# Modulation and input projections of an AdaLN transformer block: from two stages to one

## The chip, the cores and the metric

The kernel runs on one core of a Trainium2 chip. The metric is device time in microseconds (us) of one execution. Five engines work side by side, each on its own list of instructions, and meet only at semaphores: TensorE (PE, matrix products; its weight loads are shown apart as PEld), VectorE (DVE), ScalarE (ACT), GpSimd (POOL) and SyncE (SP), which here only issues transfers (DMA). ACT issues transfers too, between its own instructions.

## The reference, cut to what matters

```python
mod = (_silu(L0_c) @ L0_wmod).reshape(L0_c.shape[0], 6, 1, -1)      # c: 2 x 512, wmod: 512 x 3072
sa, ca, ga, sb, cb, gb = (mod[:, 0], ..., mod[:, 5])
ga = (2 * (ga >= 0) - 1) * jnp.maximum(jnp.abs(ga), 0.25)           # gb the same
h = _layernorm(x, axis=-1) * (1 + ca) + sa                          # x: 2 x 2048 x 512
x = x + ga * _L0_attn_ref(h, Wq, Wk, Wv, Wo)                        # q = h @ Wq.T, k = h @ Wk.T, v = h @ Wv.T, ...
h = _layernorm(x, axis=-1) * (1 + cb) + sb
x = x + gb * _L0_ffn_ref(h, ...)                                    # 8 experts, top 2
```

Everything is float32. `sa` and `ca` (first shift and scale) are wanted by the very first thing that is done to `x`; `ga`, `sb`, `cb` and `gb` only after the attention.

## The kernel before, in words

The program is a row of stages, with a barrier of all engines between two: modulation, projections, attention, mix and gate, routing, experts. The change touches the first two, which take the first 240 us or so.

**Modulation** (`modulation`, from L135). SP fetches `c`, then `wmod` as four slices of 128 rows (1536 KB each, L164), then what the next stage wants first: four blocks of `x`, the identity, the scales of q, the three weights, four more blocks of `x` (L1576 to L1582). PE multiplies silu(c) with the four slices (L224): six rows of 512 columns (tile `m_pm`), each a matmul with only two stationary columns, put by `tile_position` on four strips of the array, so that up to four of them share it at once. DVE makes six finished rows of them (`m_row`, L200 to L214). SP writes the rows to DRAM (`mod_dram`, L172) and reads each back as a copy on all 128 partitions (`rows_bc`, L176), first `SA` and `CA` and then the other four. The block ends when the first two are spread; the SP of the next stage waits for the others before it goes on to fetch `x`.

**Projections** (`projections`, from L233). The 4096 tokens are 32 blocks of 128; four blocks make a load, and there are eight loads, two in each pass of a loop (`Fori`). For a load DVE takes the statistics of its four blocks (L89 to L107), ending with the reciprocal deviation `p_rstd`. For a block it then runs two operations, `centre` (L121, subtracts the mean, multiplies with the row of 1 + ca) and `shift` (L126, multiplies with `p_rstd`, adds the row of sa), each 128x512. PE transposes the block in four pieces (L406, tile `p_tp`, two of these), ACT copies all four out in one operation (L341, tile `p_ht`). When a load is transposed, PE projects it in six items: four of q and one of k (L422) and one of v (L426), into four buffers `p_po`. For each of the first five items ACT takes a rounded copy (`p_hi`, L350), DVE what is left over (`p_lo`, L304), and ACT then issues two transfers of 256 KB to DRAM (L360, L365); v is copied into `v_all` (L371).

The order is written out by hand. PE goes item 0 of load s, transposes of block 0 of load s+1, item 1, transposes of block 1, and so on to item 3; items 4 and 5 follow with no transposes between. DVE does the statistics of load s+1 between the last `p_lo` of load s-1 and the first of load s, and then alternates the normalization of a block with a `p_lo`. ACT alternates `p_hi`, the two transfers and the copy of a transposed block.

A record of PE in the trace is half of a float32 matmul, so four matmuls of an item are eight records.

Of the kernel before, what the change touches and what calls it, by code (L numbers as in the profile page):

```python
# [7 lines left out]
F32 = mybir.dt.float32  # L8
# [20 lines left out]
SA, CA, GA, SB, CB, GB = range(6)  # L29
# [38 lines left out]
class LayerNorm:  # L68
# [66 lines left out]
def modulation(nc, c_t, wmod, mod_dram, rows_bc, fetch, rest_in):  # L135


    with ExitStack() as ctx:
        m = Mem(nc, ctx)
        ct = m.sb("m_ct", [P, C, B])  # L140
        th = m.sb("m_th", [P, C, B])
        act_c = m.sb("m_act", [P, C, B])
        w = m.sb("m_w", [P, C, 6 * DM])
        row = m.sb("m_row", [P, 6, DM])
        mag = m.sb("m_mag", [P, 2, DM])
        sgn = m.sb("m_sgn", [P, 2, DM])
        pm = m.ps("m_pm", [P, 6, DM])
        c_in = m.sem("c_in")
        w_in = [m.sem(f"w_in{k}") for k in range(C)]
        tanh_done = m.sem("tanh_done")  # L150
        silu_step = m.sem("silu_step")
        mod_done = m.sem("mod_done")
        row_step = m.sem("row_step")
        rows_done = m.sem("rows_done")
        mod_out = m.sem("mod_out")
        bc_in = m.sem("bc_in")

        with nc.Block() as block:

            @block.sync  # L160
            def _(sp):
                sp.dma_start(ct[:], c_t.rearrange("(k p) b -> p k b", p=P)).then_inc(c_in, 16)
                for k in range(C):
                    sp.dma_start(w[:, k, :], wmod[k * P:(k + 1) * P, :]).then_inc(w_in[k], 16)  # L164
                fetch(sp)

                def spread(rows, arrived):

                    sp.wait_ge(rows_done, rows[-1] + 1)
                    for v in rows:  # L170
                        q = 32 * (v % 4)
                        sp.dma_start(mod_dram[v], row[q:q + B, v, :]).then_inc(mod_out, 16)  # L172
                    sp.wait_ge(mod_out, (rows[-1] + 1) * 16)
                    for v in rows:
                        for b in range(B):
                            sp.dma_start(rows_bc[:, b, v, :], mod_dram[v, b, :].partition_broadcast(P)).then_inc(arrived, 16)  # L176


                spread((SA, CA), bc_in)
# [1491 lines left out]
```

## Time and profile before

| | us |
|---|---|
| median of 3 runs | 2206.84 |
| the three runs | 2206.88, 2206.84, 2202.53 |
| the profiled execution, own time | 2202.01 |
| its span in the trace | 2200.2 |
| end of the modulation's matmuls | 21.0 |
| first matmul of the projections | 52.3 |
| first transfer of the attention stage | 240.4 |

The trace starts at 0. The projections' matmuls fill the time from 52.3 us on; ahead of them lie 52 us in which PE does little. The rest of the span, from 240 us, belongs to stages that the change leaves as they are.

### The profile page before, as it was taken

How to read it: one execution, taken by the hardware profiler on the slowest of the kernel's cores; microseconds unless marked ns; L12 is line 12 of the kernel's file. 1: busy time of each engine (PE TensorE's matmuls, PEld its weight loads, DVE VectorE, ACT ScalarE, POOL GpSimd, SP SyncE). 2: the span in 40 equal slices, each digit the busy share in tenths (PEclk: the TensorE clock that was granted, in tenths of full speed). 3: DMA queues.
4: the chain of work that ended last, by engine and by line, in shares of the span. 5: the costliest groups of instructions: out<-in, count | busy, mean ns of one | idle time of the engine just before them, and what ended most of it. 6: DMA issues, size and time to landing. Idle time of an engine off the chain costs nothing. (4 is left out here: it accounts for less than half of the span.)

```text
span 2200.2 us, 49942 instructions
## 1 busy us (share of the span) xinstructions
PE 1936.1 (88%) x17520; PEld 1372.8 (62%) x17521; DVE 1518.8 (69%) x3313; ACT 1219.8 (55%) x2287; POOL 412.5 (19%) x556
## 2 busy tenths in 40 slices
PE   2999599999999999999999999779954999999996
PEld 0555378777777787877877778635542555555553
DVE  3554288888888888887888888657756555555554
ACT  1222288888888888888888888601115222222221
POOL 0000000000000000000000000000001566666664
PEclk7999699999999999999999999989955999999998
DMA  7453412111121211111212111066663344444454
GB/s 259 153 162 115 126 38 53 46 48 47 28 69 28 66 28 47 48 47 28 66 28 67 43 32 28 11 199 223 226 223 84 65 83 78 80 79 83 78 80 61
DMA packets 121529, 184.58 MB, mean 84 GB/s; under 512 B 20620, under 2 KB 72972, under 8 KB 118552
## 3 DMA queue, kind: packets, MB, share of 16 engines
q1 hardware_dynamic: 78072, 97.48, 15.9%
q0 software_dynamic: 22528, 46.75, 11.5%
q10 hardware_dynamic: 20736, 37.76, 4.8%
q8 instruction: 124, 2.03, 0.4%
q14 instruction: 69, 0.57, 0.1%
HBM read 116.63 MB, written 65.30 MB: 83 GB/s over the span
## 5 line engine op out<-in xcount | busy, mean ns | idle before, releaser
L669 ACT ACTIVATE a_xs<-a_xs,a_mn 128x1664 f32<-128x1664 f32 (+15 forms) x512 | 614.5, 1202 | 97.6 <-DVE a_mn L620 96.1
L746 PE MATMUL a_t<-a_idn,a_xs 128*128 128x128 f32 x4352 | 632.5, 277 | 14.5 <-ACT a_rt L691 9.9
L620 DVE CUSTOM_DVE_ANT_0 a_xs<-a_s,a_dist 128x1024 f32<-128x1024 f32 (+7 forms) x512 | 503.4, 987 | 188.8 <-PE a_s L721 185.9
L746 PEld LDWEIGHTS a_t<-a_idn,a_xs 128*128 128x128 f32 x4352 | 496.7, 141 | 126.7 <-issue 32.3
L721 PE MATMUL a_s<-a_kp,a_qp 128*128 128x512 f32 (+3 forms) x1280 | 448.4, 416 | 52.2 <-DVE a_mn L620 33.1
L685 ACT ACTIVATE a_pt<-a_t 128x512 f32<-128x512 f32 x704 | 398.3, 589 | 79.8 <-PE a_t L746 79.1
L630 DVE COPY a_pt<-a_t 128x512 f32<-128x512 f32 x384 | 264.0, 687 | 43.1 <-PE a_t L746 42.8
L758 PE MATMUL a_o<-a_pt,v_all 128*32 128x128 f32 x8704 | 290.7, 275 | 0.0
L586 POOL COPY a_recw<-a_rec 128x256 f32<-128x256 f32 x64 | 25.7, 402 | 1311.8 <-DVE a_rec L636 1311.8
L721 PEld LDWEIGHTS a_s<-a_kp,a_qp 128*128 128x128 f32 x1280 | 205.1, 192 | 79.6 <-DVE a_mn L620 59.9
L758 PEld LDWEIGHTS a_o<-a_pt,v_all 128*32 128x32 f32 x8704 | 221.9, 109 | 48.9 <-issue 37.1
L1371 PE MATMUL e_pz<-w,e_xtt 128*128 x576 | 193.9, 480 | 24.2 <-issue 23.9
L620 DVE CUSTOM_DVE_ANT_0 a_xs<-a_s,a_dist,a_mn 128x1024 f32<-128x1024 f32 (+7 forms) x256 | 207.1, 809 | 1.1 <-PE a_s L721 1.0
L1389 PE MATMUL e_py<-w,e_hzt 128*128 x432 | 197.2, 592 | 0.7 <-ACT e_hzt L1424 0.7
L1431 ACT ACTIVATE e_th<-e_z 128x352 f32<-128x352 f32 x72 | 35.7, 496 | 226.4 <-DVE e_z L1464 226.4
L1371 PEld LDWEIGHTS e_pz<-w,e_xtt 128*128 128x128 f32 x576 | 106.2, 194 | 88.1 <-issue 44.1
L880 PE MATMUL g_pp<-g_wo,g_ot 128*128 (+1 forms) x256 | 120.2, 618 | 29.9 <-DVE g_wo L924 23.6
L1528 POOL DMA_INDIRECT out<-e_ys,e_goal x72 | 117.8, 1636 | 93.0 <-POOL e_goal L1522 59.0
L1389 PEld LDWEIGHTS e_py<-w,e_hzt 128*128 128x128 f32 x432 | 82.0, 190 | 84.8 <-issue 69.8
L1510 POOL COPY e_where<-slot_token 128x1 uint32 (+1 forms) x72 | 66.6, 925 | 272.5 <-PEq L1349 272.5
L422 PE MATMUL p_po<-p_ht,p_wq 128*128 128x512 f32 x256 | 116.4, 600 | 0.8 <-ACT p_ht L341 0.8
L1482 DVE SCALAR_TENSOR_TENSOR e_part<-e_yb,e_weight,rows_bc 128x512 f32<-128x512 f32 x144 | 101.9, 748 | 15.8 <-DVE e_yb L1476 15.8
(145 smaller groups left out, 1724.7 us busy)
## 6 DMA issues: line engine op xcount, KB each, us to landing
a_qp<-q_dram SPq DMA_DIRECT2D x256, 128.0 KB, 3.2
p_xt<-x SPq DMA_DIRECT2D x32, 256.0 KB, 3.2
q_dram<-p_hi ACTq DMA_DIRECT2D x32, 256.0 KB, 2.5
q_dram<-p_lo ACTq DMA_DIRECT2D x32, 256.0 KB, 2.8
a_kp<-k_dram SPq DMA_DIRECT2D x32, 256.0 KB, 5.6
o_dram<-a_os POOLq DMA_DIRECT2D x128, 64.0 KB, 1.8
g_ot<-o_dram SPq DMA_DIRECT2D x32, 256.0 KB, 4.0
g_xt<-x SPq DMA_DIRECT2D x32, 256.0 KB, 2.8
```

The costliest lines, as they stand in the source:

```text
L422: last = nc.tensor.matmul(po[bank][:], w, ht[:, u, c, :], start=(c == 0), stop=(c == C - 1))
L620: nc.vector.tensor_tensor_reduce(out=xs[:, n % XR, r, row:row + b - a], in0=sp_ps[hs % 2][:, 0:b - a], in1=dst[:, off + a:off + b], scale= ...
L630: nc.vector.tensor_copy(pt[:, s % PR, :], bank(n, b)[:]).then_inc(copied["D"], 1)
L669: nc.scalar.activation(xs[:, n % XR, r, a:b], xs[:, n % XR, r, a:b], ACT.Exp, scale=-1.0, bias=mn[:, n % XR, r, 1 + small:2 + small], accu ...
L685: nc.scalar.activation(pt[:, s % PR, :], bank(n, b)[:], ACT.Copy).then_inc(copied["A"], 1)
L721: last = nc.tensor.matmul(sp_ps[hs % 2][:, c - a:e - a], qp[:, pair.load % 2, r, h // 2, qb % 2 * P:(qb % 2 + 1) * P], kp[:, pair.u % 2, c ...
L746: last = nc.tensor.transpose(bank(n, b)[:, r * P:(r + 1) * P], xs[:, n % XR, r, b * P:(b + 1) * P], idn[:])
L758: last = nc.tensor.matmul(op[r * D:(r + 1) * D, small, :], v_all[:, pair.batch * NB + c, pair.group * D:(pair.group + 1) * D], pt[:, s % P ...
L880: last = nc.tensor.matmul(pp[l % RP][:], ot[:, l % RO, g, :], w, start=(g == 0), stop=(g == G - 1))
L1371: last = nc.tensor.matmul(pz[l % 2][:, 0:HF], xtt[:, l % 2, c, :], w1[:, c, bass.ds(e * HF, HF)], start=(c == 0), stop=(c == C - 1))
L1389: last = nc.tensor.matmul(py[l % 2][:], hzt[:, l % 2, c * P:(c + 1) * P], w2[:, c, bass.ds(e * DM, DM)], start=(c == 0), stop=(c == len(HC ...
L1528: pool.indirect_dma_start(out, bass.IndirectOffsetOnAxis(ap=goal[:, l % RX:l % RX + 1], axis=0), ys[:, l % RY, :], None, bounds_check=(NT ...
```

## The change

The two stages become one function, `project_inputs`, with one block and no barrier inside. `wmod` is fetched in two parts: the two rows wanted first (512 KB per slice) behind the first four blocks of `x`, the other four rows after the weights and four further blocks. DVE no longer applies the rows `CA` and `SA`: one operation per block, `whiten`, subtracts the mean and multiplies with the reciprocal deviation. PE turns the two rows into columns, and ACT applies them per partition when it copies the transposes out, as four operations of 128x128 with a scale and a bias operand each, since each quarter of the features has columns of its own. The other four rows are computed on PE, DVE and SP behind load 0 (`side_rows`, `other_rows`). The loop over pairs of loads is written out.

```diff
+    def whiten(self, nc, out, src, j):
+        return nc.vector.tensor_scalar(out, src, self.mean[:, j, 0:1], self.rstd[:, j:j + 1], ALU.subtract, ALU.mult)
...
+            @block.sync
+            def _(sp):
+                def load(k):
+                    if k >= RX:
+                        sp.wait_ge(h_done, k - RX + 1)
+                    sp.dma_start(xt[:, k % RX, :], x[k * P:(k + 1) * P, :]).then_inc(x_in[k % RX], 16)
+                sp.dma_start(ct[:], c_t.rearrange("(k p) b -> p k b", p=P)).then_inc(c_in, 16)
+                for k in range(SUP):
+                    load(k)
+                sp.dma_start(idn[:], ident).then_inc(idn_in, 16)
+                for k in range(C):
+                    sp.dma_start(wm[:, k, 0:2 * DM], wmod[k * P:(k + 1) * P, 0:2 * DM]).then_inc(w_in[k], 16)
+                sp.dma_start(q_scale[:], q_scales).then_inc(weights_in, 16)
+                for weight, src in ((wq, wq_t), (wk, wk_t), (wv, wv_t)):
+                    sp.dma_start(weight[:], src.rearrange("(k p) n -> p k n", p=P)).then_inc(weights_in, 16)
+                for k in range(SUP, RX):
+                    load(k)
+                for k in range(C):
+                    sp.dma_start(wm[:, k, 2 * DM:], wmod[k * P:(k + 1) * P, 2 * DM:]).then_inc(rest_w_in[k], 16)
+                for k in range(RX, RX + SUP):
+                    load(k)
+                sp.wait_ge(rows_done, SIDE)
...
+            def _(dve):
...
+                def norm(k):
+                    if k >= RH:
+                        dve.wait_ge(tp_done, k - RH + 1)
+                    ln.whiten(nc, hn[:, k % RH, :], xt[:, k % RX, :], k % SUP).then_inc(h_done, 1)
+                def columns():
+                    for v in range(2):
+                        dve.wait_ge(first_done, v + 1)
+                        nc.vector.tensor_copy(first[0:B, v, :], pm[v][0:B, :]).then_inc(first_copied, 1)
+                    dve.wait_ge(turned, 1)
+                    for v in range(2):
+                        src = pm[0][:, v * C * B:(v + 1) * C * B].rearrange("p (c b) -> p c b", b=B)
+                        nc.vector.tensor_scalar(cols[:, v, :, :], src, float(v), None, ALU.add).then_inc(cols_done, 1)
...
+                statistics(0)
+                for j in range(SUP):
+                    norm(j)
+                columns()
+                for s in range(LOADS):
+                    if s + 1 < LOADS:
+                        statistics(s + 1)
+                    for item in range(PAIRS):
+                        if s + 1 < LOADS and item < SUP:
+                            norm((s + 1) * SUP + item)
+                        split(s, item)
+                    if s == 0:
+                        other_rows()
...
-                    nc.scalar.activation(ht[:, u, :, j * P:(j + 1) * P], tp[l % RT][:], ACT.Copy).then_inc(ht_done, 1)
+                    for c in range(C):
+                        last = nc.scalar.activation(ht[:, s % 2, c, j * P:(j + 1) * P], tp[k % RT][:, c, :], ACT.Identity,
+                                                    scale=cols[:, CA, c, b:b + 1], bias=cols[:, SA, c, b:b + 1])
+                    last.then_inc(ht_done, 1)
...
+                def first_rows():
+                    pe.wait_ge(silu_step, 2)
+                    for k in range(C):
+                        pe.wait_ge(w_in[k], 16)
+                        for v in range(2):
+                            last = nc.tensor.matmul(pm[v][0:B, :], act_c[:, k, :], wm[:, k, v * DM:(v + 1) * DM],
+                                                    start=(k == 0), stop=(k == C - 1))
...
+                def side_rows():
+                    for k in range(C):
+                        pe.wait_ge(rest_w_in[k], 16)
+                        for v in range(SIDE):
+                            q = 32 * v
+                            last = nc.tensor.matmul(pm[1][q:q + B, :], act_c[:, k, :], wm[:, k, (2 + v) * DM:(3 + v) * DM],
+                                                    start=(k == 0), stop=(k == C - 1), tile_position=(0, q))
+                    last.then_inc(side_done, 1)
```

On **PE** at the start of the program, before (L224 modulation, L406 transposes, L422 item 0 of q; a row ending in x24 stands for 24 matmuls):

```order
2 L224 MATMUL m_pm<-m_w,m_act 2x512 x24
3 L158 UNCONDITIONAL_BRANCH
4 L395 UNCONDITIONAL_BRANCH
5 L406 MATMUL p_tp<-p_idn,p_hn 128x128 x16
6 L444 UNCONDITIONAL_BRANCH
7 L444 ISA
8 L414 ISA
9 L422 MATMUL p_po<-p_ht,p_wq 128x512 x4
10 L402 REGISTER_ALU
```

The same place now, down to the first item (L370 transposes, L378 the two rows, L385 rows to columns, L410 an item):

```order
1 L363 UNCONDITIONAL_BRANCH
2 L370 MATMUL p_tp<-p_idn,p_hn 128x128 x8
3 L378 MATMUL m_pm<-m_w,m_act 2x512 x8
4 L385 MATMUL m_pm<-p_idn,m_first 128x2 x8
5 L370 MATMUL p_tp<-p_idn,p_hn 128x128 x8
6 L410 MATMUL p_po<-p_ht,p_wq 128x512 x4
```

The modulation's 24 matmuls ahead of all transposes have become 8, which stand behind the transposes of the first two blocks; the other 16 stand behind load 0.

On **DVE** between load 0 and load 1, now. Before, the statistics (there L89 to L107) followed the last `p_lo` directly:

```order
31 L290 SCALAR_TENSOR_TENSOR p_lo<-p_po,p_hi 128x512
32 L275 TENSOR_SCALAR m_sgn<-m_pm 2x512
33 L278 SCALAR_TENSOR_TENSOR m_mag<-m_sgn,m_pm 2x512
34 L281 TENSOR_SCALAR m_mag<-m_mag 2x512
35 L283 SCALAR_TENSOR_TENSOR m_row<-m_sgn,m_mag 2x512
36 L270 COPY m_row<-m_pm 2x512
37 L272 TENSOR_SCALAR m_row<-m_pm 2x512
38 L275 TENSOR_SCALAR m_sgn<-m_pm 2x512
39 L278 SCALAR_TENSOR_TENSOR m_mag<-m_sgn,m_pm 2x512
40 L281 TENSOR_SCALAR m_mag<-m_mag 2x512
41 L283 SCALAR_TENSOR_TENSOR m_row<-m_sgn,m_mag 2x512
42 L90 BN_STATS p_stats<-p_xt 128x6 x4
```

Ten operations, which wait for PE's `side_rows`, have come between the last `p_lo` of load 0 and the statistics of load 2, the blocks of which PE transposes during load 1.

On **ACT** in one item, before:

```order
13 L350 ACTIVATE p_hi<-p_po,p_q_scale 128x512
14 L352 ISA
15 L354 REGISTER_ALU
16 L360 ISA
17 L360 REGISTER_ALU
18 L360 DMA q_dram<-p_hi 128x512
19 L360 ISA
20 L360 DMA q_dram<-p_lo 128x512
21 L337 ISA
22 L340 REGISTER_ALU
23 L341 ACTIVATE p_ht<-p_tp 128x4x128
```

And now, from the statistics' root (L118) on:

```order
6 L118 ACTIVATE p_std<-p_var 128x4
7 L332 ACTIVATE p_hi<-p_po,p_q_scale 128x512
8 L339 DMA q_dram<-p_hi 128x512
9 L339 DMA q_dram<-p_lo 128x512
10 L321 ACTIVATE p_ht<-p_tp,m_cols 128x128 x4
```

One operation for a transposed block has become four, and the register instructions of the loop are gone.

## Rows read from the trace of the kernel before

**Rows 1.** The page, busy time of each engine (share of the span), instructions.
```profile
PE 1936.1 (88%) x17520; PEld 1372.8 (62%) x17521; DVE 1518.8 (69%) x3313; ACT 1219.8 (55%) x2287; POOL 412.5 (19%) x556
```

**Rows 2.** Windows: start:end, length, busy per engine (instructions), granted clock, DMA share, GB/s.
```profile
52.30:76.52 24.22, 24.22 (x88) 13.47 (x89) 13.22 (x28) 5.94 (x10) 0.00 (x0) 0.93 0.45 146
76.52:100.02 23.50, 22.71 (x90) 12.65 (x89) 13.26 (x28) 6.54 (x11) 0.00 (x0) 1.00 0.49 159
217.50:238.52 21.02, 20.38 (x72) 10.86 (x70) 3.69 (x5) 4.22 (x7) 0.00 (x0) 1.00 0.35 127
```

**Rows 3.** Timeline to the first projection: start, length, what [idle before it, releaser].
```profile
8.20 3.37 PE L224 MATMUL m_pm<-m_w,m_act 128*2 128x512 f32 x12 [8.20 <-DMA m_w<-wmod]
...
19.11 1.89 PE L224 MATMUL m_pm<-m_w,m_act 128*2 128x512 f32 x12 [1.78 <-DMA m_w<-wmod]
...
21.60 0.69 DVE L206 TENSOR_SCALAR m_sgn<-m_pm 2x512 f32<-2x512 f32 x1
...
27.53 0.68 DVE L214 SCALAR_TENSOR_TENSOR m_row<-m_sgn,m_mag 2x512 f32<-2x512 f32 x1
...
35.14 3.68 SPq L176 DMA_DIRECT2D rows_bc<-mod_dram  x8
39.98 2.47 DVE L89 BATCH_NORM_STATS2 p_stats<-p_xt 128x6 f32<-128x512 f32 x4 [11.78 <-PEq L65]
...
44.26 0.16 DVE L107 TENSOR_TENSOR p_rstd<-p_new,p_inv 128x4 f32<-128x4 f32 x1
...
46.10 1.09 PE L406 MATMUL p_tp<-p_idn,p_hn 128*128 128x128 f32 x4 [25.10 <-DVE p_hn L126]
...
52.30 5.32 PE L422 MATMUL p_po<-p_ht,p_wq 128*128 128x512 f32 x8 [0.78 <-ACT p_ht L341]
```

**Rows 4.** Windows of the start, columns as in rows 2; the clock is third from last.
```profile
21.00:46.00 25.00, 0.00 (x0) 0.00 (x0) 12.23 (x28) 1.49 (x2) 0.00 (x0) 0.58 0.71 230
46.00:52.30 6.30, 4.43 (x16) 2.87 (x17) 6.19 (x11) 2.39 (x4) 0.00 (x0) 0.50 0.57 166
...
54.00:56.00 2.00, 2.00 (x4) 0.86 (x3) 1.30 (x5) 0.00 (x0) 0.00 (x0) 0.60 0.01 4
```

**Rows 5.** Timeline from load 0 into load 1, PE and DVE.
```profile
74.47 2.46 DVE L89 BATCH_NORM_STATS2 p_stats<-p_xt 128x6 f32<-128x512 f32 x4
...
76.52 3.60 PE L422 MATMUL p_po<-p_ht,p_wq 128*128 128x512 f32 x8
...
78.74 0.16 DVE L107 TENSOR_TENSOR p_rstd<-p_new,p_inv 128x4 f32<-128x4 f32 x1
...
80.10 0.75 DVE L126 SCALAR_TENSOR_TENSOR p_hn<-p_hn,p_rstd,rows_bc 128x512 f32<-128x512 f32 x1
...
80.91 0.66 PE L406 MATMUL p_tp<-p_idn,p_hn 128*128 128x128 f32 x4 [0.79 <-DVE p_hn L126]
```

**Rows 6.** Timeline of PE and ACT around one item of load 1.
```profile
85.27 3.60 PE L422 MATMUL p_po<-p_ht,p_wq 128*128 128x512 f32 x8
...
88.91 0.69 ACT L350 ACTIVATE p_hi<-p_po,p_q_scale 128x512 fp32r<-128x512 f32 x1 [0.61 <-PE p_po L422]
...
89.14 3.60 PE L422 MATMUL p_po<-p_ht,p_wq 128*128 128x512 f32 x8
...
91.50 0.60 ACT L341 ACTIVATE p_ht<-p_tp 128x512 f32<-128x512 f32 x1 [1.90 <-issue]
```

**Rows 7.** Groups by form (count | busy, mean ns), whole span.
```profile
L350 ACT ACTIVATE p_hi<-p_po,p_q_scale 128x512 fp32r<-128x512 f32 x32 | 22.0, 687 | 46.4 <-PE p_po L422 46.4
L350 ACT ACTIVATE p_hi<-p_po 128x512 fp32r<-128x512 f32 x8 | 4.8, 599 | 7.6 <-PE p_po L422 7.6
L1163 ACT ACTIVATE r_signs<-r_picked,r_between 128x128 f32<-128x128 f32 x72 | 25.5, 372 | 32.0 <-PE r_picked L1143 32.0
L212 DVE TENSOR_SCALAR m_mag<-m_mag 2x512 f32<-2x512 f32 x2 | 0.8, 418 | 0.1
```

**Rows 8.** Timeline of ACT inside the attention, two copies back to back.
```profile
1127.60 1.06 ACT L685 ACTIVATE a_pt<-a_t 128x512 f32<-128x512 f32 x2
```

More of the change, by code:

```diff
@@ L28 @@
 QSCALE = -1.0 / float(np.sqrt(D))
-SA, CA, GA, SB, CB, GB = range(6)
+SA, CA = range(2)
+GA, SB, CB, GB = range(4)
 E, HF = 8, 352
@@ L132, in row_of, with project_inputs @@
     return rows_bc[:, bass.ds(n // 2, 1), v, :].rearrange("p o n -> p (o n)")
-def modulation(nc, c_t, wmod, mod_dram, rows_bc, fetch, rest_in):
+def project_inputs(nc, x, c_t, wmod, mod_dram, wq_t, wk_t, wv_t, ident, q_scales, rows_bc, v_all, q_dram, k_dram):
+    RX, RH, RT, RO, RS = 8, 4, 2, 4, 2
+    LOADS = NT // SUP
+    ITEMS = G + 2
+    PAIRS = G + 1
+    SIDE = 4
     with ExitStack() as ctx:
         m = Mem(nc, ctx)
+        ln = LayerNorm(m, "p", SUP)
         ct = m.sb("m_ct", [P, C, B])
@@ L142, in modulation @@
         act_c = m.sb("m_act", [P, C, B])
-        w = m.sb("m_w", [P, C, 6 * DM])
-        row = m.sb("m_row", [P, 6, DM])
+        wm = m.sb("m_w", [P, C, 6 * DM])
+        first = m.sb("m_first", [P, 2, DM])
+        cols = m.sb("m_cols", [P, 2, C, B])
+        row = m.sb("m_row", [P, SIDE, DM])
         mag = m.sb("m_mag", [P, 2, DM])
         sgn = m.sb("m_sgn", [P, 2, DM])
-        pm = m.ps("m_pm", [P, 6, DM])
-        c_in = m.sem("c_in")
-        w_in = [m.sem(f"w_in{k}") for k in range(C)]
@@ L307, in split @@
                                                    op1=ALU.subtract).then_inc(lo_done, 1)
-                def body(n, more):
-                    for u in range(2):
-                        ahead = u == 0 or more
-                        after = (n, 1) if u == 0 else (n + 1, 0)
-                        if ahead:
-                            statistics(*after)
-                        for item in range(PAIRS):
-                            if ahead and item < SUP:
-                                norm(after[0], after[1] * SUP + item)
-                            split(n, u, item)
@@ L368, in values @@
-                def values(n, u):
-                    bank = (u * ITEMS + G + 1) % RO
-                    act.wait_ge(out_done, 2 * ITEMS + (n * 2 + u + 1) * ITEMS)
-                    nc.scalar.activation(v_all[:, bass.ds(n * BODY + u * SUP, SUP), :],
-                                         po[bank][:].rearrange("p (j c) -> p j c", c=P), ACT.Copy).then_inc(v_done, 1)
-                def body(n, more):
-                    for u in range(2):
-                        ahead = u == 0 or more
-                        after = (n, SUP) if u == 0 else (n + 1, 0)
-                        if ahead:
-                            ln.root(nc, act, n * 2 + u + 1)
-                        for item in range(PAIRS):
-                            high(n, u, item)
-                            if ahead and item < SUP:
-                                transposed(after[0], after[1] + item)
-                        values(n, u)
@@ new lines, in _ @@
+                ln.root(nc, act, 0)
+                act.wait_ge(weights_in, 4 * 16)
+                act.wait_ge(cols_done, 2)
+                for j in range(SUP):
+                    transposed(j)
+                for s in range(LOADS):
+                    if s + 1 < LOADS:
+                        ln.root(nc, act, s + 1)
+                    for item in range(PAIRS):
+                        high(s, item)
+                        if s + 1 < LOADS and item < SUP:
+                            transposed((s + 1) * SUP + item)
+                    values(s)
```

327 lines of the change are left out of this document (134 added, 193 removed).

## The prediction

> **What bounds the kernel now.** I read four views. The page's first section says that PE is busy for 88% of the span, more than any other engine [rows 1]; but that is an average over stages, so the second view is the windows, one for each load of the projections. There PE works 22.71 of 23.50 us in a load that has a next one to transpose, and nearly always in the last load [rows 2]. The 0.79 us that are missing are one wait in the load, ahead of the first transposes, for DVE's normalized block [rows 5]; the same wait stands in loads 1 to 5, and about half of it in load 6. So inside the projections only PE's work counts, and a faster DVE is worth at most that wait. The third view is the timeline of the start. The first projection begins at 52.30 us. Ahead of it PE's last modulation matmul ends at 21.0, DVE makes rows until 28.2, SP's spread of them keeps the barrier shut until about 40, and DVE's statistics, though their `x` had been fetched long before, begin at 39.98 [rows 3]. That stretch is a serial chain in which nobody is busy, and it is where the change works. The fourth view is ACT within one item: how much room is there for what is moved onto it?
>
> **The start.** I rebuild the chain to the first item from the rows. The last three slices of `wmod` (1536 KB each) let PE begin at steps that average (19.11 - 8.20) / 3 = 3.64 us [rows 3], so 0.42 KB per ns. Now 1024 KB of `x`, 64 KB of identity and 4 x 512 KB come first. Measured from the first slice's arrival at 8.2 us with 1536 KB, the last `x` is there at 8.2 - 512/422 = 7.0 us and the last small slice at 8.2 + 1600/422 = 12.0 us. DVE ends the fourth statistics some 0.6 us after the last block, 7.6. From the end of the statistics (39.98 + 2.47) to the end of `p_rstd` (44.42) it was 1.97 us [rows 3], so 9.6. One `whiten` is a tensor-scalar operation from SBUF to SBUF; the nearest row is 418 ns for 512 columns [rows 7], though with constants instead of per-partition operands, and the 750 ns of `shift` [rows 5] is the other bound. I take 418: 10.05. PE then transposes two blocks at 1.09 us each [rows 3]: 12.3, when all slices are there. The two first rows stand on the same columns of the array and can't share it. Before, six rows on four strips needed two turns per slice, 3.37 us for the first slice and 1.89 for the last [rows 3]. Two rows on one strip are two turns again: 3.4 + 3 x 1.8 = 8.8, to 21.1. Packing is lost and nothing is gained in PE's time for a third of the rows. The second copy out (0.7), eight small matmuls that turn rows to columns (no row; between 0.3 and the 2.2 of eight full transposes, I take 1.0), and two small DVE operations with their handovers (0.5) lead to 23.4. ACT copies four blocks, 1.5 us each (next part), to 29.5. First item at 29.6 instead of 52.3: **22.7 us gained**. Bounds: 26 if the two rows run at the higher clock and the turn is cheap, 17 if they stay at the lower one.
>
> **ACT.** One operation of 597 ns for a block becomes four of 128x128 with two per-partition operands. A 128x128 operation out of PSUM with one such operand takes 372 ns [rows 7] (it also accumulates). A second operand costs 687 - 599 = 88 ns, by the two forms of `p_hi` [rows 7]. Two copies back to back take 1.06 us [rows 8] where one takes 0.60 [rows 6], so neighbours overlap by 0.14. Four pieces: 4 x 0.46 - 3 x 0.14 = 1.4; with a little for the handover I take **1.5 us**, 0.9 more than the 0.60 of now; bounds 0.6 (pieces cost by column alone) and 1.84 (no overlap). The chain of ACT within an item, from the start of `p_hi` to the end of the copy, is 92.10 - 88.91 = 3.19 us [rows 6], and becomes 4.1. PE's item with a block's transposes takes 89.14 - 85.27 = 3.9 us [rows 6]. So ACT falls behind by 0.2 us per item and by 0.9 over the four; the two items without transposes let it catch up, and PE, with four `p_po` and two `p_tp`, does not feel it inside a load. It shows at one place: the last `p_hi`, and with it the last `p_lo` and the statistics behind it on DVE, come 0.9 later. The Trainium skill, "ScalarE: Activation LUTs", section "What ACT_TABLE_LOAD costs", speaks against the cut into pieces: a fixed 186 ns per operation, about 93 for each per-partition operand, neighbours overlapping by 93. As an estimate from that page a block costs 1.64 us, ACT falls behind by 0.36 per item, and the sum below would come out 2.5 us worse. The row with one operand is 372 ns where the page would have 386, so the trace agrees on that much; no row has two operands at this size.
>
> **Steady loads.** In load 1 the statistics start at 74.47, `p_rstd` ends at 78.90 and `shift` at 80.85, and PE starts the transposes at 80.91 after 0.79 of idleness [rows 5]. With one `whiten` right behind `p_rstd` the end is 79.3, 1.5 us earlier, less the 0.9 that ACT is late: 0.6 earlier. The wait shrinks from 0.8 to 0.2, in loads 2 to 5, and goes in load 6: **2.8 us gained**, bounds 0 and 3.6.
>
> **The other rows, between load 0 and load 1.** PE: four slices with four rows on four strips, one turn each, half of 1.89: 4 x 0.93 = **3.7 us lost**. All four now write different partitions of one `m_pm` buffer, where before each row had its own; no row shows that, and if they took turns it would be 14.9. DVE: the ten operations wait for all of it, and took 21.60 to 28.21, 6.6 us, before [rows 3]. Behind them are queued the statistics of load 2 (4.4 us to the end of `p_rstd` [rows 5]) and one `whiten`, 11.5 us from the end of PE's side rows. PE has one item, 3.6 us by its row [rows 5], and then waits for that block: 7.9 us, where it waited 0.8 before, **7.1 us lost**. ACT stands too, since its root for load 2 waits on DVE ahead of the next `p_hi`. PE then starts cold. The rows for what this costs: the granted clock was 0.58 on average from 21 to 46, where PE stood still, 0.50 from 46 to 52.3, which is the lower of its two levels (1.2 GHz), and 0.60 from 54 to 56, in the first item [rows 4]; so it falls in an idle time and comes back only some way into the work; load 0 took 24.22 us without a gap where a full load has 22.71 of work [rows 2]. **1.5 us lost**, 0 if the clock stays up. SP is past its waits by then: the row DMAs come before blocks 12 and up, which DVE wants only at the end of load 1.
>
> **The sum.** -22.7 - 2.8 + 3.7 + 7.1 + 1.5 = -13.2 us. Load 0 itself, at the lower clock at first as before, the last load, the barrier to the attention and all later stages stay; the smaller `rows_bc` is read there with operations of the same size. Against the profiled execution (2202.0) that is 2188.8. The three runs of before lie at 2202.5 and twice at 2206.9, so against the median it is 2193.6. I say 2191, between the two, 0.7% under the median.
>
> **Rivals.** *First rows at the low clock* (15%). Before, the rate nearly doubled from the first slice to the later ones [rows 3], while between 46 and 52.3 PE worked 4.43 of 6.30 us and the clock stayed at 0.50 [rows 4]. Which of the two the new start is like, no row says. At the lower clock the rows take 4 x 3.4, 4.9 us more: -8, 2194 to 2199. Against it: matmuls of the same form had the higher rate before. *Smaller side* (13%): the clock survives the gap, the pieces on ACT are near their lower bound, and the turn is short. -17 to -20, 2182 to 2189. *Side rows in turns* (6%): 11.2 us more on PE, -2, no change that can be told. *ACT becomes the pace, and it is slower* (5%). Place: the four pieces in each item. If a block costs c, ACT falls behind by 2.6 + c - 3.9 per item, four times per load, and PE's wait in each of loads 2 to 6 grows by what exceeds the 0.9 of above. The gain is gone from c = 2.15 us, 0.54 per piece, on; at 0.6 per piece ACT is 4.5 late, which costs 3.6 x 5 = 18 us: +5, 2207 to 2212. Against it: 372 ns with one operand and 88 for another. *The change doesn't do what it says* (3%): if the `x` ahead of the small slices, or a queue of SP, delay these by 10 us, nothing else hides it, and -3 is left, 2199 to 2204. The written-out loop, with more instructions to fetch, could eat as much; no row prices it.
>
> **Chances.** The forecast has 58%, with 2185 to 2198 as its own range. A measurement of this kernel tells about 0.2% (4.4 us) from no change. Faster: forecast, low clock, smaller side, 85% after a little off for a low clock together with a dear ACT; same 9%: side rows in turns and part of the third rival; slower 6%. The range 2180 to 2200 takes in the first three cases on either basis.
>
> **What would show it.** In the changed trace: the first item at 29 to 31 us; the two first rows from about 12 to 21, their first slice at half the rate of the last; four pieces on ACT at about 0.46 us each, starts 0.35 apart; the steady load near 22.9 us with a wait of 0.2 ahead of its first transposes; between load 0 and load 1 3.7 us of side matmuls, and in load 1 one wait of PE of 8 us with the clock at 0.5 behind it. I am wrong if the first item is past 36, if steady loads are longer than 23.5, or if the stages past the projections move.

## The result and the profile after

The changed kernel takes 2192.9 us (median of 4 runs, 2191.66 to 2194.06) against 2206.26 for the kernel before. The ratio is 0.9943, with a 95% interval of 0.9926 to 0.9960: 0.6% faster, 13.4 us by the medians. Timed again, with more executions, it was 2189.26 against 2204.06, ratio 0.9936 (0.9922 to 0.9949), 14.8 us by the medians. Forecast were 2191 and 13.2 us. One slow execution of the kernel before, 3082.7 us at a granted clock of 0.585, is left out of the ratio of the last experiment.

I go through the trace in the order of the prediction's sum. First the page of the changed kernel, its span and the busy time of each engine, against [rows 1]:

```profile
span 2192.3 us, 49479 instructions
...
PE 1943.4 (89%) x17528; PEld 1376.6 (63%) x17529; DVE 1489.8 (68%) x3283; ACT 1247.0 (57%) x2383; POOL 413.5 (19%) x556
```

PE is busy for slightly longer than before, ACT 27 us longer, DVE 29 us shorter. None of these sums says anything of the time; PE's waits do.

The timeline of the start, against [rows 3] (start, length, engine, line, operation, what it waited for):

```profile
9.23 1.92 DVE L127 TENSOR_SCALAR p_hn<-p_xt,p_mean,p_rstd 128x512 f32<-128x512 f32 x4
...
9.92 1.94 PE L370 MATMUL p_tp<-p_idn,p_hn 128*128 128x128 f32 x8 [9.92 <-DVE p_hn L127]
11.79 8.77 PE L378 MATMUL m_pm<-m_w,m_act 128*2 128x512 f32 x16
...
21.33 0.66 PE L385 MATMUL m_pm<-p_idn,m_first 2*128 2x2 f32 x8 [0.77 <-DVE m_first L259]
...
22.35 5.71 ACT L321 ACTIVATE p_ht<-p_tp,m_cols 128x128 f32<-128x128 f32 x16 [14.16 <-DVE m_cols L263]
...
28.20 5.75 PE L410 MATMUL p_po<-p_ht,p_wq 128*128 128x512 f32 x8 [1.85 <-ACT p_ht L321]
```

The two first rows took 8.77 us where 8.8 were worked out, the turn of rows into columns 0.66 where 1.0 was, and the four blocks' sixteen pieces on ACT 5.71 where 6.1 were. The first item starts at 28.20 instead of 52.30.

The 8.77 us are not all at one rate. The records of the two rows start some 0.86 us apart up to 15.2 us and 0.43 apart from 15.7 on. These are the spacings that the weight loads of an item have at a granted clock of 0.50 (70.12 to 70.97) and of 1.00. The column of the granted clock reads 1.00 for this whole stretch, so it doesn't show the change, and the spacing has to be read instead. In the six traces with both rows on one strip the rows take 7.93 to 9.00 us.

Between load 0 and load 1, and into load 2, PE's timeline reads as follows; [rows 5] has the same place before:

```profile
49.27 3.73 PE L414 MATMUL p_po<-p_wv,p_ht 128*128 128x128 f32 x32
52.94 3.62 PE L394 MATMUL m_pm<-m_w,m_act 128*2 128x512 f32 x32
56.48 3.70 PE L410 MATMUL p_po<-p_ht,p_wq 128*128 128x512 f32 x8
68.36 1.11 PE L370 MATMUL p_tp<-p_idn,p_hn 128*128 128x128 f32 x4 [8.17 <-DVE p_hn L127]
69.27 5.63 PE L410 MATMUL p_po<-p_ht,p_wq 128*128 128x512 f32 x8
...
93.36 0.60 PE L370 MATMUL p_tp<-p_idn,p_hn 128*128 128x128 f32 x4
```

The side rows take 3.6 us on PE (so four rows in one bank do share the array), then PE stands for 8.17 us for DVE's block, and the next item takes 5.63 us instead of 3.60. At 93.36, in load 2, the first transposes start without a wait. DVE's own rows show what was in the way at 56 to 68 us:

```profile
56.62 0.68 DVE L275 TENSOR_SCALAR m_sgn<-m_pm 2x512 f32<-2x512 f32 x1 [5.41 <-PE m_pm L394]
...
62.55 0.69 DVE L283 SCALAR_TENSOR_TENSOR m_row<-m_sgn,m_mag 2x512 f32<-2x512 f32 x1
63.27 2.47 DVE L90 BATCH_NORM_STATS2 p_stats<-p_xt 128x6 f32<-128x512 f32 x4
...
67.76 0.55 DVE L127 TENSOR_SCALAR p_hn<-p_xt,p_mean,p_rstd 128x512 f32<-128x512 f32 x1
```

The windows of load 0, load 1, load 2 and the last load (start:end, length, busy per engine, granted clock third from last), against [rows 2], and of two stretches inside load 1:

```profile
28.20:52.94 24.74, 24.74 (x89) 13.58 (x89) 6.42 (x14) 8.94 (x21) 0.00 (x0) 0.92 0.37 136
56.48:89.92 33.44, 25.27 (x92) 13.90 (x89) 17.62 (x37) 9.41 (x22) 0.00 (x0) 0.85 0.58 199
89.92:112.42 22.50, 22.50 (x91) 12.73 (x89) 9.59 (x24) 9.91 (x23) 0.00 (x0) 1.00 0.52 167
...
202.41:223.45 21.04, 20.90 (x74) 11.14 (x72) 3.70 (x5) 4.05 (x7) 0.00 (x0) 1.00 0.36 132
...
60.00:68.00 8.00, 0.18 (x1) 0.00 (x0) 7.21 (x20) 0.78 (x2) 0.00 (x0) 0.69 0.15 45
68.00:72.00 4.00, 3.64 (x8) 2.09 (x9) 1.51 (x3) 1.51 (x4) 0.00 (x0) 0.50 0.95 278
```

A load now takes 22.50 us with PE busy for all of it, where it took 23.50. In PE's idle time of load 1 the granted clock fell to 0.50, the lower of its two levels, and 68 to 72 us ran at 0.50.

Term by term:

| | forecast, us | measured, us |
|---|---|---|
| start of the first item | -22.7 | -24.1 (52.30 to 28.20) |
| load 0 | 0 | +0.5 (24.22 to 24.74) |
| side matmuls | +3.7 | +3.5 (52.94 to 56.48) |
| load 1, wait and clock | +8.6 | +9.9 (23.50 to 33.44) |
| loads 2 to 6 | -2.8 | -4.5 (116.96 to 112.49) |
| sum | -13.2 | -14.7 |

The first transfer of the attention stage starts at 225.6 instead of 240.4 us, 14.8 earlier, which agrees. But the two first spans differ by 7.9 us only (2200.2 and 2192.3). Of the other 6.9 us, 4.7 are in the mix-and-gate stage: from its first weight transfer to the start of the last write of its normalized rows it took 196.6 us before and 201.3 after, with the same instructions. Some 0.5 us are in the attention stage and 1.7 in what follows the mix-and-gate stage. The first experiment asks whether the 4.7 us belong to the change.

### The profile page after: what moved, and what is told of

Its sections match the earlier page's. It is cut to its first block and busy times, and to the rows that moved or that the text cites. A ratio compares the mean times of both kernels' runs of the same rounds, so it can differ in the third digit from the quotient of the medians.

```text
span 2192.3 us, 49479 instructions
## 1 busy us (share of the span) xinstructions
PE 1943.4 (89%) x17528; PEld 1376.6 (63%) x17529; DVE 1489.8 (68%) x3283; ACT 1247.0 (57%) x2383; POOL 413.5 (19%) x556
## 5 line engine op out<-in xcount | busy, mean ns | idle before, releaser
L1358 PE MATMUL e_pz<-w,e_xtt 128*128 x576 | 192.0, 477 | 24.3 <-issue 24.1
L410 PE MATMUL p_po<-p_ht,p_wq 128*128 128x512 f32 x256 | 118.9, 611 | 1.9 <-ACT p_ht L321 1.9
```

The lines of the kernel that those rows point to most:

```text
L410: last = nc.tensor.matmul(po[bank][:], w, ht[:, s % 2, c, :], start=(c == 0), stop=(c == C - 1))
L1358: last = nc.tensor.matmul(pz[l % 2][:, 0:HF], xtt[:, l % 2, c, :], w1[:, c, bass.ds(e * HF, HF)], start=(c == 0), stop=(c == C - 1))
```

## The experiments

### Both kernels again: `look_before`, `look_after`

> The kernel before, once more, for its trace. In the first trace the mix-and-gate stage (from its first weight transfer to the last write of its normalized rows) took 196.6 us (1430.0 to 1626.6). Theory A: the 5 us by which that stage was longer in the changed kernel (201.3) come and go between executions, since the stage hangs on transfers; then this trace may show anything from 196 to 202. Theory B: they belong to the change; then this trace shows 196 to 197 again.

> The changed kernel once more, timed closer. Projections end near 223 us again (223.3 and 237.9 in the two first traces), as nothing in them hangs on chance. Theory A: ratio near 0.9935, 14.6 us over the whole, with the mix-and-gate stage anywhere between 196 and 202 us. Theory B: that stage stays at 201 and the ratio is 0.996 to 0.997, as 10 us.

The tiles' views give, for each trace, the first and last start of an operation (count, shortest/median/longest ns, first and last start). The first fence is the second trace of the kernel before, the second that of the changed kernel:

```profile
L841 SPq DMA_DIRECT2D g_wo<-wo_t x1: 395/395/395, 1430.4 to 1430.4; - x1
...
L1004 ACTq DMA_DIRECT2D h_dram<-g_hn x32: 386/387/1822, 1472.3 to 1631.4; - x32
```
```profile
L828 SPq DMA_DIRECT2D g_wo<-wo_t x1: 400/400/400, 1416.5 to 1416.5; - x1
...
L991 ACTq DMA_DIRECT2D h_dram<-g_hn x32: 385/387/1782, 1456.5 to 1615.8; - x32
```

The stage took 201.0 us in the kernel before this time and 199.3 in the changed one. Over the eleven traces of all kernels here it lies between 195.8 and 201.3, and the experts between 491.8 and 497.7, while the attention stage is 1189.3 to 1190.7 every time. So the kernel before alone shows 4.4 of the 4.7 us, from 196.6 to 201.0; theory B has fallen. The experts are taken here from the first gather of their rows to the start of their last write. The second pair of spans differs by 18.7 us (2204.5 and 2185.8) where the first differs by 7.9, and both pairs have their attention start 14.8 us apart. The gain is that of the projections, and one pair of spans can't be read for it.

The second pair also shows how sure the first two terms of the table are. There the first item moves from 51.98 to 28.99, 23.0 us, and load 0 goes from 25.23 to 24.69, because the first item of the kernel before took 6.34 us instead of 5.32. Start and load 0 together give 23.6 us in the first pair and 23.5 in the second; how they divide changes from execution to execution.

### The side rows where DVE has room: `rows_late`

```diff
-                    if s == 0:
+                    if s == LOADS - 2:
                         other_rows()
...
-                    if s == 0:
+                    if s == LOADS - 2:
                         side_rows()
...
+                for k in range(RX + SUP, NT):
+                    load(k)
                 sp.wait_ge(rows_done, SIDE)
```

> The side rows (16 matmuls on TensorE, ten operations on VectorE, then their spread) move from behind load 0 to behind load 6, where VectorE has no statistics and no further blocks to normalize; nothing else changes. My theory: PE's 8 us of idleness in load 1 are the ten operations and the statistics queued behind them. Then that wait goes altogether (0 to 0.3 us), the 5.6 us item behind it runs at full clock again, load 1 takes 22.5 us instead of 33.4 with the side rows, and the last load grows by the 3.6 us of side matmuls alone, the spread hidden under it: 9 to 10 us faster than the changed kernel, 23 to 25 us faster than before. Rival: the wait is one for the blocks 8 to 11 of x or for the clock, then load 1 keeps 5 us or more of it. Second rival: the spread of the rows now ends past the projections, then the attention starts some us late and the gain is 5 or less.

Besides the two places, SP now fetches the blocks of `x` from 12 on before it waits for the rows; the changed kernel fetched them behind the spread. The expectation left this edit out.

Ratio to before 0.9896 (0.9879 to 0.9912), median 2181.42, 7.8 us below the changed kernel where 9 to 10 were expected. PE's waits inside the projections are gone: from the first item at 27.56, load 0 ends at 51.81, load 1's transposes start at 55.24 without a wait and the item behind them takes 3.60. PE's last matmul ends at 211.8. That confirms the queue on DVE as the cause of the 8 us, and of the clock behind it; blocks 8 to 11 of `x`, which are fetched at the same place of SP's list as before, were not the reason. The second rival is partly right: the attention starts at 217.65, 5.9 us behind PE instead of 2.3 in the changed kernel. But the spread was not late: its last transfer was issued at 204.1, and SP had them all at 212.4. ACT's timeline shows why:

```profile
199.40 0.69 ACT L333 ACTIVATE p_hi<-p_po,p_q_scale 128x512 fp32r<-128x512 f32 x1 [4.20 <-issue]
...
201.87 0.69 ACT L333 ACTIVATE p_hi<-p_po,p_q_scale 128x512 fp32r<-128x512 f32 x1 [1.79 <-DMA q_dram<-p_lo]
203.43 0.33 ACTq L340 DMA_DIRECT2D q_dram<-p_hi  x1
203.79 0.96 ACTq L340 DMA_DIRECT2D q_dram<-p_lo  x1
209.30 0.69 ACT L333 ACTIVATE p_hi<-p_po,p_q_scale 128x512 fp32r<-128x512 f32 x1 [6.74 <-DMA q_dram<-p_lo]
```

ACT stood 6.74 us for a transfer that must free the buffer of `p_hi`. It was behind before that: the ten operations still stand ahead of the first `p_lo` of the last load on DVE, which starts at 197.57, 2.4 us after its `p_hi` had ended, and ACT, which issues both transfers behind it, stood 4.20 us ahead of the next `p_hi`. The view of transfers from 199 to 212 us (count, size, median us from issue to landing) has them behind the spread, eight copies of 256 KB:

```profile
rows_bc<-mod_dram SPq DMA_DIRECT2D x8, 256.0 KB, 7.0
q_dram<-p_lo ACTq DMA_DIRECT2D x4, 256.0 KB, 5.4
q_dram<-p_hi ACTq DMA_DIRECT2D x3, 256.0 KB, 5.8
```

On the page of the changed kernel the same two land in 2.9 and 2.5 us, and in the same stretch of `woven`, below, where no spread runs beside them, in 2.8 and 2.4.

### The two first rows on two strips: `late_strips`

```diff
-                            last = nc.tensor.matmul(pm[v][0:B, :], act_c[:, k, :], wm[:, k, v * DM:(v + 1) * DM],
-                                                    start=(k == 0), stop=(k == C - 1))
+                            last = nc.tensor.matmul(pm[v][32 * v:32 * v + B, :], act_c[:, k, :],
+                                                    wm[:, k, v * DM:(v + 1) * DM], start=(k == 0), stop=(k == C - 1),
+                                                    tile_position=(0, 32 * v))
...
-                        nc.vector.tensor_copy(first[0:B, v, :], pm[v][0:B, :]).then_inc(first_copied, 1)
+                        nc.vector.tensor_copy(first[0:B, v, :], pm[v][32 * v:32 * v + B, :]).then_inc(first_copied, 1)
```

> As rows_late, and the two first rows are put on two strips of the array (columns 0 and 32), so that they can share it. My theory: in the changed kernel each slice takes two turns, 8.8 us in all, because both rows stand on one strip. On two strips it is one turn per slice, so the first rows end about 4 us earlier and the first item of projections starts at 24 instead of 28.2: 4 us faster than rows_late. Rival: the slices' arrival (12 us for the last by my estimate) sets the end, or the lower clock doubles the turns that are left; then it is 2 us or less.

```profile
11.84 4.12 PE L379 MATMUL m_pm<-m_w,m_act 128*2 128x512 f32 x16
...
24.31 6.50 PE L412 MATMUL p_po<-p_ht,p_wq 128*128 128x512 f32 x8 [1.71 <-ACT p_ht L322]
```

The rows take 4.12 us instead of 8.77 (7.97 in `rows_late`), and the first item starts at 24.31, 3.3 us before that of `rows_late`. The slices had arrived. How long the slow part at the start lasts differs between executions; the two traces below with the same start have 5.31 and 4.65 us for the rows and the first item at 25.48 and 25.70. The weight loads compare both kernels in the fast part, the changed kernel first and then `late_strips`. One strip takes a record every 0.43 us, two strips take two:

```profile
16.10 0.09 PEld L378 LDWEIGHTS m_pm<-m_w,m_act 128*2 128x2 f32 x1 [0.34 <-issue]
16.53 0.09 PEld L378 LDWEIGHTS m_pm<-m_w,m_act 128*2 128x2 f32 x1 [0.34 <-issue]
```
```profile
14.08 0.09 PEld L379 LDWEIGHTS m_pm<-m_w,m_act 128*2 128x2 f32 x2 [0.34 <-issue]
14.51 0.09 PEld L379 LDWEIGHTS m_pm<-m_w,m_act 128*2 128x2 f32 x2 [0.34 <-issue]
```

But the first item takes 6.50 us instead of 5.35, at a granted clock of 0.50 from 20 to 28 us. So 2.1 us are left at PE's last matmul (209.7 against 211.8). Median 2178.2, ratio 0.9890 (0.9872 to 0.9908); the intervals of this and the last overlap, so the 2 us rest on the traces. PE's last matmul in the two traces below, 209.6 and 209.4, agrees. Expected were 4 us.

### How many pieces on ACT: `one_piece` and `eight_pieces`

The lines that are replaced are the same; first one piece, then eight:

```diff
-                    for c in range(C):
-                        last = nc.scalar.activation(ht[:, s % 2, c, j * P:(j + 1) * P], tp[k % RT][:, c, :], ACT.Identity,
-                                                    scale=cols[:, CA, c, b:b + 1], bias=cols[:, SA, c, b:b + 1])
+                    last = nc.scalar.activation(ht[:, s % 2, :, j * P:(j + 1) * P], tp[k % RT][:], ACT.Identity,
+                                                scale=cols[:, CA, 0, b:b + 1], bias=cols[:, SA, 0, b:b + 1])
```
```diff
                     for c in range(C):
-                        last = nc.scalar.activation(ht[:, s % 2, c, j * P:(j + 1) * P], tp[k % RT][:, c, :], ACT.Identity,
-                                                    scale=cols[:, CA, c, b:b + 1], bias=cols[:, SA, c, b:b + 1])
+                        for h in range(2):
+                            last = nc.scalar.activation(ht[:, s % 2, c, j * P + h * 64:j * P + h * 64 + 64],
+                                                        tp[k % RT][:, c, h * 64:h * 64 + 64], ACT.Identity,
+                                                        scale=cols[:, CA, c, b:b + 1], bias=cols[:, SA, c, b:b + 1])
```

> ScalarE copies a transposed block in one operation of 128x512 with one scale and one bias per partition, as if all four quarters of the features had the columns of the first (that part of the modulation is changed). My theory, from the changed kernel's trace: in a steady load ScalarE's chain just fits into PE's item of 3.87 us with four pieces, so one piece brings nothing there, 22.5 us per load as before; it brings 0.8 us per block where PE stands waiting for the first four blocks, so the first item starts at 25 instead of 28.2 to 29.0, 3 us. Rival: four pieces cost something in each load, then loads get shorter than 22.5.

> ScalarE copies a transposed block in eight operations of 128x64. By the starts of the four pieces (0.35 us apart) a block should take 7 x 0.30 + 0.40 = 2.5 us instead of 1.51. My theory: the chain per item grows from 3.84 to 4.8 us, 0.95 over PE's item, four times, less 0.3 of room: PE waits 3.5 us ahead of the first transposes of loads 2 to 6, a load takes 26 us, and with 4 us at the start the projections end near 245, later than in the kernel before. Rival: ScalarE's lag is taken up by the buffers and the two items without transposes, then loads stay at 22.5 and only the start is 4 us later.

Each has one timed execution, the traced one: 2182.16 and 2211.05 us; the kernel before had a median of 2202.88 beside them. With one piece the first item starts at 26.14, some 2.5 us earlier than with four (28.20 and 29.0 in two traces), and a steady load is 22.50 us all the same (87.42 to 109.92). So four pieces cost nothing in a steady load, and the changed kernel gives up about 2 to 3 us for them at its start. With eight, the groups by form and PE's timeline in loads 2 and 3 read:

```profile
L322 ACT ACTIVATE p_ht<-p_tp,m_cols 128x64 f32<-128x64 f32 x256 | 79.0, 425 | 69.1 <-DVE p_lo L290 31.1 <-PE p_tp L372 18.5 <-DVE m_cols L263 13.5
```
```profile
92.64 3.60 PE L412 MATMUL p_po<-p_ht,p_wq 128*128 128x512 f32 x8
98.33 0.65 PE L372 MATMUL p_tp<-p_idn,p_hn 128*128 128x128 f32 x4 [2.10 <-DVE p_hn L127]
98.82 5.30 PE L412 MATMUL p_po<-p_ht,p_wq 128*128 128x512 f32 x8
...
119.14 3.60 PE L412 MATMUL p_po<-p_ht,p_wq 128*128 128x512 f32 x8
125.12 0.66 PE L372 MATMUL p_tp<-p_idn,p_hn 128*128 128x128 f32 x4 [2.37 <-DVE p_hn L127]
```

A block takes 2.48 us on ACT (2.5 expected), PE waits 2.1 to 2.4 us in loads 2 to 6 (3.5 expected; why it is less was not followed up), loads take 24.8 to 26.8 us, and the attention starts at 245.5, 5.1 us later than in the kernel before. So the slower rival of the prediction is real, with its place and its mechanism; four pieces are just on this side of it. The long loads, 26.5 and 26.8 us, have an item of 5.3 us behind the wait, the first of them at a granted clock of 0.66 (98.3 to 102 us); behind the next wait, of 2.37 us, the clock stayed at 1.00 and the load took 24.8. Of the five waits three were followed by the lower clock.

### One operation or two on DVE: `two_ops`

```diff
-                    ln.whiten(nc, hn[:, k % RH, :], xt[:, k % RX, :], k % SUP).then_inc(h_done, 1)
+                    ln.centre(nc, hn[:, k % RH, :], xt[:, k % RX, :], k % SUP, ones[:]).then_inc(mid_done, 1)
+                    dve.wait_ge(mid_done, k + 1)
+                    ln.shift(nc, hn[:, k % RH, :], k % SUP, zeros[:]).then_inc(h_done, 1)
```

> The one whiten operation is replaced by two of the form that the kernel before has, with a tile of ones and a tile of zeros in the place of the rows; all else as in the changed kernel. My theory: the block is normalized 1.0 us later (two times 0.75 for 0.55), there is 0.3 us of room, so PE waits 0.7 us ahead of the first transposes of loads 2 to 6, as in the kernel before, 23.2 us per load, 3.5 us over five loads, and 1 us more in load 1. Rival: the wait went because the registers of the loop went, then the loads stay at 22.5.

```profile
93.53 0.75 DVE L122 SCALAR_TENSOR_TENSOR p_hn<-p_xt,p_mean,p_ones 128x512 f32<-128x512 f32 x1
94.31 0.75 DVE L128 SCALAR_TENSOR_TENSOR p_hn<-p_hn,p_rstd,p_zeros 128x512 f32<-128x512 f32 x1
...
95.12 0.66 PE L376 MATMUL p_tp<-p_idn,p_hn 128*128 128x128 f32 x4 [0.39 <-DVE p_hn L128]
```

The one timed execution took 2190.01 us. The wait is back at 0.33 to 0.39 us in four of the five loads (1.14 in one), and such a load takes 23.05 us (95.12 to 118.17), 0.55 more than with one operation. Before it was 23.50. So of the 1.0 us that a load lost, about half came from one operation instead of two. The other half is left for what else differs; the written-out loop with its fewer register instructions on DVE and ACT is my guess, and no run tries it. The load with the wait of 1.14 took 23.86, so that over all five loads 3.6 of the 4.5 us came back, 0.7 per load as expected; why that one load is longer was not found.

### The spread out of the way: `side_ahead` and `woven`

Both stand on `late_strips`. In `side_ahead` TensorE's side rows go behind load 5, and the ten operations stay behind load 6:

```diff
-                    if s == LOADS - 2:
+                    if s == LOADS - 3:
                         side_rows()
```

In `woven` TensorE's side rows are behind load 0 as in the changed kernel; `other_rows` yields behind each of its operations, and SP issues one broadcast per block:

```diff
                         split(s, item)
-                    if s == LOADS - 2:
-                        other_rows()
+                        if s and item < SUP:
+                            next(steps, None)
...
+                for k in range(24, NT):
+                    load(k)
+                    v, b = divmod(k - 24, B)
+                    sp.dma_start(rows_bc[:, b, v, :], mod_dram[v, b, :].partition_broadcast(P)).then_inc(rest_in, 16)
```

> As late_strips, but PE computes the side rows behind load 5 instead of load 6, so that VectorE can begin the ten operations at once behind load 6 and the spread starts 5 us earlier. In rows_late the spread of 2 MB held up a transfer of projections, and ScalarE stood 6.7 us for it at 202.6 to 209.3, which it could not make good before the end: the attention started 5.8 us behind PE's last matmul instead of 2.5. My theory: with the spread 5 us earlier ScalarE stands earlier and makes good 0.8 us in each item that is left, so the attention starts 3 to 4 us behind the last matmul, 2 to 3 us faster than late_strips, 25 to 27 faster than before. Rival: the stall of ScalarE only moves, and the gain is 0.

> As late_strips, but PE computes the side rows behind load 0, VectorE does one of the ten operations behind each p_lo of items 0 to 3 in loads 1 to 3, and SP issues one of the eight broadcasts behind each of the last eight blocks of x. My theory: both costs that the side rows still had are then gone, the queue on VectorE because no operation stands ahead of the statistics, and ScalarE's stall on its transfers because 256 KB at a time leave the queues room: no wait of PE over 0.5 us in loads 1 to 6, no wait of ScalarE for a transfer over 1 us, and the attention starts 2.5 to 3 us behind PE's last matmul, 1.5 us before side_ahead. Rival: single broadcasts in the steady loads, where ScalarE's chain has no room, set it back, and PE waits 1 us or more in loads 4 to 6. Over the whole kernel both lie between 2174 and 2179, too close to side_ahead to tell by the time.

In `side_ahead` ACT stands 5.2 us instead of the 6.3 of `late_strips`, and the attention starts at 213.46, 3.9 us behind PE's last matmul (209.6) and 2 us before that of `late_strips` (215.4). The stall moved and shrank, and part of it was made good. The earlier spread need not be the only reason. The ten operations now start at 186.67, right behind load 6, and hold the first `p_lo` of the last load back for 0.3 us instead of 2.4. In `woven` the stall is gone. The waits of its projections, in total us, times and longest, and ACT's last rows:

```profile
PEld p_tp L378 <- DVE p_hn L127: 1.9, 5, 0.8
...
ACT p_hi L340 <- DMA q_dram<-p_lo: 0.5, 1, 0.5
```
```profile
209.49 0.60 ACT L352 ACTIVATE v_all<-p_po 128x512 f32<-128x512 f32 x1 [2.97 <-PE p_po L423]
211.72 1.28 ACT L665 ACT_TABLE_LOAD   x1 [1.64 <-PEq L66]
```

PE's matmuls have no wait from the first item to the last (PEld, a weight load that waits 0.8 us at most, does so beside a running matmul), ACT's only one for a transfer is 0.5 us, and the attention starts at 211.7, 2.3 us behind PE's last matmul. `woven` changes two things at once, the place of the ten operations and the pace of the broadcasts; no run parts the two. By the time the three can't be told apart: 2178.2, 2179.12 and 2176.98, ratios 0.9890 (0.9872 to 0.9908), 0.9895 (0.9878 to 0.9911) and 0.9884 (0.9866 to 0.9901). All three beat both kernels: 1.1% below before, and about 0.5% below the changed one.

## Why the prediction was right

Where two values stand with "against" between them, the forecast is the first.

**What bounds the kernel.** Right: only PE's waits in the projections counted. DVE lost 29 us of work and ACT gained 27, and the time followed neither. What I had not weighed is that the later stages carry 5 us each of their own from execution to execution; the base of the sum, 2202.0 or 2206.9, was as uncertain as the largest error of a term.

**The start.** -22.7 against -24.1. The chain held step by step, but each step was put a little high: `x` arrived some 0.5 us earlier, the turn took 0.66 for 1.0, the copies 5.71 for 6.1. `whiten` was low instead: 540 ns on average where I took 418 from the row with constants. The rival of the low clock did not come: 8.77 us for the first rows, not 13.5; only the first slice or so ran at the lower rate, as worked out. That 8.8 was hit so closely is partly luck, as six traces show 7.93 to 9.00. The rows on two strips take 4.1 to 5.3 us, so the packing that the working gave up was worth about 3 to 4 us at this place, and some 2 us at PE's last matmul.

**ACT.** Pieces of 461 ns and 1.51 us per block, forecast 0.46 and 1.5, so both rows that were added up (372 with one operand, 88 for another) carried over. The step that was mis-sized is what follows: I took ACT to fall behind by 0.2 us per item, 0.9 in a load. The trace has the starts of `p_hi` 3.87 us apart, PE's own step, and no lag, as in these rows of ACT in load 2 of the changed kernel:

```profile
97.43 0.69 ACT L332 ACTIVATE p_hi<-p_po,p_q_scale 128x512 fp32r<-128x512 f32 x1
...
99.85 1.51 ACT L321 ACTIVATE p_ht<-p_tp,m_cols 128x128 f32<-128x128 f32 x4 [1.73 <-DVE p_lo L290]
101.30 0.69 ACT L332 ACTIVATE p_hi<-p_po,p_q_scale 128x512 fp32r<-128x512 f32 x1
```
The chain was put at 4.1 us, the old 3.19 and 0.9 more. Of the old chain 1.90 us lay between `p_hi` and the copy ([rows 6]), and now it is 1.73, and the next `p_hi` starts 0.06 before the last piece ends. That the 0.17 us are the register instructions around the transfers, which the written-out order drops, was not tried; I had seen them in the order of instructions and not priced them. `eight_pieces` shows that the mechanism is there as soon as the chain is longer than the item, and `one_piece` that it costs nothing at four. The estimate from the Trainium skill ("ScalarE: Activation LUTs", "What ACT_TABLE_LOAD costs"), 1.64 us per block, was 0.13 above the trace.

**Steady loads.** -2.8 against -4.5. This is the term that was mis-sized, from the same error and one more: with no lag the block is ready in time and the forecast wait of 0.2 us is gone; and the gap before was worth 1.0 us and not the 0.79 that the row gives as a wait, since a load went from 23.50 to 22.50. `two_ops` gives half of that or more to the single operation.

**Side rows.** 3.7 against 3.5, and a wait of 7.9 against 8.17. The clock was 1.5 against 2.5: the item behind the wait took 2.0 us more, its transposes 0.5 more, and the item is where the price is. `rows_late` takes wait and clock away by moving the side rows of PE and the ten operations of DVE. That PE's side rows share one bank without taking turns was the uncertain bound, and it held at the cheap end.

**Load 0 and the sum.** Load 0 was forecast to stay and took 0.5 us more in the first pair, 0.5 less in the second. The terms missed by up to 1.7 us, and in both directions: the start and the steady loads gave 3.1 us more than forecast, load 0 and load 1 cost 1.6 more. That the sum is off by only 1.5 us is partly luck. So is the closeness of 2191, which lay between two bases that differ by 4.9 us. The projections' share, 14.8 us in both pairs against 13.2, is the better test. One sign of being wrong did appear, a later stage that moved by 4.7 us, and `look_before` shows that the kernel before moves as far by itself.

**The rivals.** *Slower through ACT*: not here, but shown by `eight_pieces`, with 2.48 us of ACT's time per block. I had put the point at which the gain is gone at 2.15 us; at 2.48 the projections end 5 us later than before and 19.9 later than with four pieces, of which 3.4 are the start. Where between 1.51 and 2.48 us the gain is gone was not measured. *Smaller side*: no; the clock fell in the gap, and the pieces were far from their lower bound. *Side rows in turns*: no, 3.6 us. *The x ahead of the small slices delays them*: no, PE goes from its transposes to the first rows at 11.79 without a wait.

## What to carry to other kernels

Work that is taken out of a serial start and put "on the side" has a place in each engine's list, and is paid by whoever waits for what stands behind it: here 3.5 us of matmuls cost 13.4, because ten short operations stood ahead of the statistics on an engine that is idle half of the time. Look for the place where the engine has nothing due, or give it one operation at a time. A burst of transfers has such a place too: beside 2 MB at once another engine stood 6.7 us for a buffer, and beside the same bytes in eight parts, with the ten operations out of its way as well, 0.5.

## What the runs showed of the hardware

- Two matmuls with two stationary columns each on the same strip take turns (a record of 512 columns every 0.43 us, 7.93 to 9.00 us for 16 records in six traces). On two strips they share (two records every 0.43 us, 4.12 to 5.31 us in three traces), and four on four strips that write one PSUM bank share as well (32 records in 3.6 us).
- The column of the granted clock reads 1.00 over the start of each trace, also where the records are at half their rate (0.86 us apart up to 15.2 us of the changed kernel).
- An ACT operation on 128x128 out of PSUM with two per-partition operands takes 461 ns, four of them 1.51 us; on 128x64 it is 425 ns, and eight take 2.48 us. Halving the columns saves 36 ns of 461.
- A DVE tensor-scalar operation with two per-partition operands, 128x512 float32 from SBUF to SBUF, takes 540 ns; one on 2x512 with a single constant took 418 [rows 7]. How much of the difference the operands make was not tried apart.
- The five waits of PE of 2.09 to 2.37 us in `eight_pieces` were followed by a granted clock of 0.66, 1.00, 0.59, 1.00 and 0.55. The longest of them kept 1.00. The wait of 8.17 us (9.16 in `two_ops`) was followed by 0.50 to 0.55 in all five traces that have it.
- Transfers of 256 KB from ACT landed in 5.4 and 5.8 us beside eight others of SP, and in 2.8 and 2.4 us in the same stretch without them.
- Whether the 0.5 us of a load that `two_ops` does not bring back belong to the registers of the loop was not tried, and stays open.
